# Selective scan with its decays in SBUF instead of PSUM: one change to a four-layer kernel

## The chip, the cores and the metric

The kernel runs on one core of one Trainium2 chip. The core has five engines with their own instruction streams: TensorE (PE in the rows; its weight loads are PEld), VectorE (DVE), ScalarE (ACT), GpSimd (POOL) and SyncE (SP, which here only issues transfers). They meet through semaphores. SBUF is the working memory of 128 partitions; PSUM holds eight banks of 128 x 512 float32 values, written by TensorE, read and written by VectorE and ScalarE, and not reachable for GpSimd. The metric is device time in microseconds of one execution, the median of three runs.

## The reference

Four residual layers on x of shape 4 x 256 x 256 (1024 tokens, 256 features), in float32:

```
x = x + attention(layernorm(x))            # 16 heads, 4 groups
x = x + experts(layernorm(x))              # 32 experts, top 4, and 16 small ones
x = x + mamba_pair(layernorm(x))           # two selective scans, one of them on the flipped sequence
x = x + ffn(layernorm(x))                  # weights are 16 values looked up by index: lut[idx]

# inside mamba_pair, for each direction: 512 channels, 16 states
h  = gelu(x @ w_in + b_in)
xi = silu(conv4(h @ in_w)),  z = the other half of h @ in_w
dt = softplus(low_rank(xi)),  B, C = 16 + 16 columns of xi @ xproj_w
for t in sequence:
    state = exp(dt[t] * A) * state + (dt[t] * xi[t]) * B[t]     # 512 x 16 states
    y[t]  = sum over the 16 states of state * C[t]
out = (y + D * xi) * silu(z) @ out_w
```

The change touches the scan of `mamba_pair`, and the place where the decoded weights of the last layer (`lut[idx]`) lie meanwhile.

## The kernel before, in words

The layers run one after the other. During the experts' layer VectorE decodes the looked-up weights of the last layer into `lutw`, 128 partitions x 4320 values of float32 (2160 KB), which stays in SBUF until the last layer; towards the end of the scan ScalarE and VectorE split it into a high and a low part (`table_scalar`, `table_vector`, in eight parts).

The scan (`mamba`) works on four segments (`NSEG`): two halves of 512 tokens in the forward direction, then two in the backward one. A segment has 64 steps, 256 in all. A step is one block of 128 channels (partitions) with one of the 16 states, along 512 tokens (two sequences of 256). Two steps in succession (b = 0, 1) share a row r of B and of C. Each step n passes through these stations:

- ScalarE (L2161 on) writes the decay exp(dt * A): 510 values by one exponential, and ahead of it the first column of each of the two sequences, a copy of zeros (128 x 2), which starts the state afresh. Decays lie in the three PSUM banks `da`, taken in turn by n mod 3. Before it writes, ScalarE waits until the bank is free: where GpSimd has the product of step n - 3, on that step's scan; else on VectorE's product of that step. Where the scan left the decay as it was (`stays`), the zeros are not written again.
- GpSimd (L2065 on) multiplies u by the broadcast row of B for both steps of a row in one instruction (`uB`, 128 x 1024, three buffers).
- VectorE (L2278 on) runs the scan instruction: decay times state plus uB, along 512 tokens. In 96 of the 256 steps (`on_pool`, a pattern by the step's number) the state goes to `hS` in SBUF and GpSimd multiplies it by the row of C (`hP`, behind the uB of two rows later). In the other 160 steps the state overwrites the decay in its PSUM bank, and VectorE itself multiplies it by the row of C one step later (`product`, `hV`).
- TensorE (L2387 on) adds each product hV or hP into a PSUM bank of y.

The rows of B and C are read from memory by SP's queue, which holds them in order (three and five buffers). Beside the steps each engine has its side programs: generators that yield the step at which their next piece falls due (`side_scalar`, `side_vector`, `side_tensor`). They project and convolve the next segment, compute dt, and add up the last one's output. `input_vector` is such a piece: u = dt * xi for one block of channels. The other five PSUM banks hold y (two) and what the side programs need (three).

Of the kernel before, what the change touches and what calls it, by code (L numbers as in the profile page):

```python
# [14 lines left out]
ALU = mybir.AluOpType  # L15
# [1256 lines left out]
STEPS = NSEG * SSTEP  # L1272
LASTPAIR = STEPS // PSTEP - 1
BROWS, CROWS = 3, 5
UPAIRS, CBUF, PBUF, DABUF, HBUF = 3, 4, 3, 3, 4
LATE = 4

AHEAD = 2
# [29 lines left out]
def on_pool(n):  # L1308

    return n % PSTEP % 7 in (1, 3, 5) and n % PSTEP < PSTEP - LATE  # L1310
# [57 lines left out]
def mamba(c, g, dram, wt, ws, acc, hh, hl, xn, sc, first_weights):  # L1368
# [30 lines left out]
    with ExitStack() as ctx:  # L1399
# [548 lines left out]
        def last_scalar(e):  # L1948

            yield from begin_scalar(e, NSEG - 1)  # L1950
            yield 23
            parts(e, NSEG - 1, 3)
            yield 24
            exp(e, NSEG - 1, 3)
            yield 25
            log(e, NSEG - 1, 3)
            yield 31
            keep_dt(e, NSEG - 1, 3)
            yield from table_scalar(e)

        def table_scalar(e):

            for i, p in enumerate(LPARTS):
                yield 34 + 2 * i
                e.activation(sc.lh[:, p], g.lutw[:, p], ACT.Copy).then_inc(s_lh, 1)

        def side_scalar(e, seg):
            own = first_scalar(e) if seg == 0 else middle_scalar(e, seg) if seg < NSEG - 1 else last_scalar(e)
# [9 lines left out]
        def table_vector(e, i):  # L1978
            e.wait_ge(s_lh, i + 1)
            p = LPARTS[i]  # L1980
            e.tensor_tensor(sc.ll[:, p], g.lutw[:, p], sc.lh[:, p].bitcast(F32), ALU.subtract).then_inc(s_ll, 1)

        def out_vector(e, k, m):
            e.wait_ge(s_om, KC * k + m + 1)
# [6 lines left out]

        def side_vector(e, seg):
            k = seg + 1
            yield 17 if seg else 10
            input_vector(e, seg, 2)
            if k == NSEG:
                yield 24
                out_vector(e, seg - 1, 0)
            yield 28
            input_vector(e, seg, 3)  # L2000
            if seg == 0:
                yield 51
                split_vector(e, 0)
                yield 55
                split_vector(e, 1)
                yield 58
                input_vector(e, k, 0)
                yield 59
                input_vector(e, k, 1)
                split_vector(e, 2)  # L2010
                yield 62
                split_vector(e, 3)
                return
            if k < NSEG:
                yield 33
                out_vector(e, seg - 1, 0)
            yield 42
            out_vector(e, seg - 1, 1)
            if k < NSEG:
                yield 58  # L2020
                input_vector(e, k, 0)
                yield 59
                input_vector(e, k, 1)


# [1 line left out]
        with nc.Block() as block:  # L2027
            @block.sync
            def _(e):

                for j in range(TOPK):
                    e.dma_start(sc.parts[1][:, j, :, :], dram["ys"][j * ROWS + HALF:j * ROWS + T, :]
                                .rearrange("(n p) d -> p n d", p=P)).then_inc(s_ys[TOPK + j], 16)
                first_weights()
                mamba_weights(c, dram, "bm", ws[1])
                rows = STEPS // 2
                row = lambda r, at: dram["bc"][at + r % DS:at + r % DS + 1, half_of(r // (SSTEP // 2))].broadcast_to([P, HALF])
                for i in range(rows + BEHIND):
                    if i < rows:
                        if i % (SSTEP // 2) == 0:  # L2040
                            e.wait_ge(s_bc, 16 * (i // (SSTEP // 2) + 1))
                        if i >= BROWS:
                            e.wait_ge(s_ub, i - BROWS + 1)
                        e.dma_start(RB[:, i % BROWS, :], row(i, 0)).then_inc(s_rb[i % BROWS], 16)
                    r = i - BEHIND
                    if r >= 0:
                        if r >= CROWS:
                            e.wait_ge(s_hv, vector_steps(2 * (r - CROWS) + 2))
                            e.wait_ge(s_hp, pool_steps(2 * (r - CROWS) + 2))
                        e.dma_start(RC[:, r % CROWS, :], row(r, DS)).then_inc(s_rc[r % CROWS], 16)  # L2050
# [43 lines left out]
            def _(e):  # L2094
# [66 lines left out]
                for n in range(STEPS):  # L2161
                    seg, pair, d, b, r = place(n)
                    if n % SSTEP == 0:
                        if side:
                            side.finish()
                        side = Side(side_scalar(e, seg))
                        e.wait_ge(s_A, 4)
                    if n % PSTEP < 2:
                        e.wait_ge(s_dtc, DB * seg + d + 1)
                    if n >= DABUF:  # L2170
                        if on_pool(n - DABUF):
                            e.wait_ge(s_sc, n - DABUF + 1)
                        else:
                            e.wait_ge(s_hv, vector_steps(n - DABUF + 1))
                    to, first = by_seq(da[n % DABUF][:, :]), 0 if seg < 2 else SEQ - 1
                    rest = slice(1, SEQ) if seg < 2 else slice(0, SEQ - 1)


                    stays = n >= DABUF and on_pool(n - DABUF) and place(n - DABUF)[0] // 2 == seg // 2
                    if not stays:  # L2180
                        e.activation(to[:, :, first], sc.zero[:, :], ACT.Copy).then_inc(s_da, 1)  # L2181
                    e.activation(to[:, :, rest], by_seq(dt[:, d, :])[:, :, rest], ACT.Exp,  # L2182
                                 scale=ws[seg // 2].A[:, d, r % DS:r % DS + 1]).then_inc(s_da, 2 if stays else 1)
                    if n == 0:
                        keep_dt(e, 0, 1)
                    side.advance(n % SSTEP)
# [3 lines left out]
            def _(e):  # L2190
                def product(n):
                    k, r = vector_steps(n), place(n)[4]
                    e.wait_ge(s_rc[r % CROWS], 16 * (r // CROWS + 1))
                    if k >= CBUF:
                        e.wait_ge(s_av, k - CBUF + 1)
                    e.wait_ge(s_sc, n + 1)
                    e.tensor_tensor(hV[:, k % CBUF, :], da[n % DABUF][:, :], RC[:, r % CROWS, :],  # L2197
                                    ALU.mult).then_inc(s_hv, 1)

                def gate(pair, b):  # L2200
# [77 lines left out]
                for n in range(STEPS):  # L2278
                    seg, pair, d, b, r = place(n)
                    if n % SSTEP == 0:  # L2280
                        if side:
                            side.finish()
                        side = Side(side_vector(e, seg))
                    if pair and n % PSTEP == GATE_AT:
                        for i in range(2):
                            gate(pair - 1, i)
                    e.wait_ge(s_da, 2 * n + 2)
                    e.wait_ge(s_ub, r + 1) if n else e.wait_ge(s_uf, 1)
                    way = slice(None) if seg < 2 else slice(None, None, -1)
                    a = da[n % DABUF]  # L2290
                    if on_pool(n):
                        k = pool_steps(n)
                        if k >= HBUF:
                            e.wait_ge(s_hp, k - HBUF + 1)
                        e.tensor_tensor_scan(hS[:, k % HBUF, way], a[:, way], uB[:, r % UPAIRS, b, way], 0.0,  # L2295
                                             ALU.mult, ALU.add).then_inc(s_sc, 1)
                    else:
                        e.tensor_tensor_scan(a[:, way], a[:, way], uB[:, r % UPAIRS, b, way], 0.0,  # L2298
                                             ALU.mult, ALU.add).then_inc(s_sc, 1)
                    if n and not on_pool(n - 1):  # L2300
                        product(n - 1)
                    side.advance(n % SSTEP)
# [379 lines left out]
def build(nc, dram, out):  # L2682
    with ExitStack() as ctx:
# [8 lines left out]
        g.zero = c.sb(ctx, "zero_rows", [P, XROW])  # L2692
        dram["xs"] = nc.dram_tensor("x_rows", (ROWS, XROW), F32, kind="Internal").ap()
        dram["ys"] = nc.dram_tensor("y_rows", (TOPK * ROWS, D), F32, kind="Internal").ap()
        dram["bc"] = nc.dram_tensor("bc_rows", (2 * DS, T), F32, kind="Internal").ap()

        wt = Shared()
# [54 lines left out]
        with ExitStack() as mm:  # L2752
# [4 lines left out]
                w.dtb = c.sb(mm, dr + "_dtb", [P, DB])  # L2757
            sc.wo, sc.wo_in = c.sb(mm, "w_o", [P, DB, D]), c.kept("wo_in")
            sc.yT = c.sb(mm, "y_turned", [P, 2, HALF])
            at = 0  # L2760
            def in_place(name, shape, dt=F32):
                nonlocal at
# [28 lines left out]
                out_weights(nc.sync, dram, "fm", sc)  # L2791

            hh, hl = (c.sb(mm, n, [P, KC, T], F32R) for n in ("hh", "hl"))
            xn = c.over("ln3_xn", [P, NB, D], sc.u)
            mamba(c, g, dram, wt, [wf, wb], acc, hh, hl, xn, sc, first_weights)
        finish(c, g, out, wt, acc, lh, ll)
# [69 lines left out]
```

## Time and profile before

| | us |
|---|---|
| median of three runs | 930.45 (926.12 to 932.3) |
| the profiled execution | 929.82 |
| its span, first to last instruction | 928.1 |
| stage of the scan in it | 413 to 850 |

| engine | busy us | share of the span |
|---|---|---|
| TensorE | 762.6 | 82% |
| VectorE | 762.8 | 82% |
| ScalarE | 541.6 | 58% |
| GpSimd | 658.0 | 71% |

The shares are over the whole span; the layers have different limits, so a change in one of them is read in its own stretch of time. Idle time of an engine is put down to what ended it, inferred from semaphores.

### The profile page before, as it was taken

The numbers are of one execution on the slowest core, as the hardware profiler recorded it, in microseconds if no ns is written. First come the engines' busy times: TensorE is split into PE (matmuls) and PEld (weight loads), VectorE is DVE, ScalarE is ACT, GpSimd is POOL, SyncE is SP. The second block draws the span as 40 slices with busy tenths as digits, with TensorE's granted clock in tenths as the row PEclk, the third lists the DMA queues.
The fourth block names the chain that finished last, engine by engine and source line by source line (L and its number), as shares of the span: only waits on it lengthen the run. The fifth ranks groups of instructions, "written<-read, shape, count | busy, mean of one in ns | idle before, by whom it ended". The sixth has DMA issues, their size and how long they took to land. (4 is left out here: it accounts for less than half of the span.)

```text
span 928.1 us, 13473 instructions
## 1 busy us (share of the span) xinstructions
PE 762.6 (82%) x3802; PEld 499.0 (54%) x3802; DVE 762.8 (82%) x1261; ACT 541.6 (58%) x1299; POOL 658.0 (71%) x454
## 2 busy tenths in 40 slices
PE   4889887899999993887868688786978757777998
PEld 2566655466666661435554464454645544422786
DVE  3588867678899995849989899998989989999843
ACT  1588854444444441676688776666875776552432
POOL 3178852577777871249989899899998999995000
PEclk9899998899999997998988799889998988899999
DMA  3000008699889827126556545655556555652001
GB/s 116 1 1 1 0 13 321 246 413 336 304 277 363 301 99 213 43 65 166 158 148 197 165 129 159 184 141 162 144 164 176 154 157 155 170 156 62 1 1 46
DMA packets 67347, 141.77 MB, mean 153 GB/s; under 512 B 12688, under 2 KB 23312, under 8 KB 65104
## 3 DMA queue, kind: packets, MB, share of 16 engines
q1 hardware_dynamic: 56432, 117.62, 41.2%
q0 software_dynamic: 6048, 18.59, 5.6%
q10 hardware_dynamic: 4800, 4.78, 1.5%
q8 instruction: 28, 0.46, 0.2%
q14 instruction: 39, 0.32, 0.1%
HBM read 129.92 MB, written 11.04 MB: 152 GB/s over the span
## 5 line engine op out<-in xcount | busy, mean ns | idle before, releaser
L2080 POOL TENSOR_TENSOR uB<-u,rows_B 128x1024 f32<-128x1024 f32 x127 | 298.4, 2358 | 0.1
L2298 DVE TENSOR_TENSOR_SCAN da<-da,uB 128x512 f32<-128x512 f32 x160 | 193.1, 1220 | 20.9 <-ACT da L2182 18.7
L2323 PE MATMUL ya<-ident,hV 128*128 128x128 f32 x560 | 98.7, 308 | 48.8 <-DVE hV L2197 48.6
L2090 POOL TENSOR_TENSOR hP<-hS,rows_C 128x512 f32<-128x512 f32 x96 | 122.0, 1271 | 18.7 <-DVE hS L2295 12.4
L2323 PEld LDWEIGHTS ya<-ident,hV 128*128 128x128 f32 x560 | 73.9, 157 | 100.4 <-DVE hV L2197 72.0
L2295 DVE TENSOR_TENSOR_SCAN hS<-da,uB 128x512 f32<-128x512 f32 x96 | 115.8, 1206 | 7.7 <-issue 3.9
L2197 DVE TENSOR_TENSOR hV<-da,rows_C 128x512 f32<-128x512 f32 x160 | 107.0, 670 | 0.8 <-DMA rows_C<-bc_rows 0.8
L1232 PE MATMUL gups<-wring,xT 128*128 128x448 f32 x252 | 104.9, 539 | 0.0
L2181 ACT ACTIVATE da<-zero 128x2 f32<-128x2 f32 x160 | 27.7, 173 | 128.4 <-DVE hV L2197 127.8
L1140 POOL DMA_INDIRECT xg<-x_rows,li x63 | 68.7, 1090 | 37.0 <-issue 16.5
L1147 POOL DMA_INDIRECT y_rows<-y,yi x63 | 73.9, 1173 | 21.4 <-issue 18.0
L2182 ACT ACTIVATE da<-dt,fm_A 128x510 f32<-128x510 f32 x128 | 85.1, 674 | 0.0
L2182 ACT ACTIVATE da<-dt,bm_A 128x510 f32<-128x510 f32 x128 | 84.5, 674 | 0.0
L1069 DVE SCALAR_TENSOR_TENSOR lutw<-eq,lutb,lutw 128x865 f32<-128x865 bf16 x75 | 83.5, 1113 | 0.0
L372 POOL TENSOR_TENSOR prob<-prob,ri 128x1024 f32<-128x1024 f32 x32 | 60.6, 1895 | 23.0 <-DVE ri L535 23.0
L606 ACT ACTIVATE prob<-sps,mx 128x256 f32<-128x256 f32 x128 | 59.0, 479 | 7.3 <-DVE mx L531 7.2
L1232 PEld LDWEIGHTS gups<-wring,xT 128*128 128x128 f32 x252 | 47.4, 189 | 26.8 <-issue 23.5
L2323 PEld LDWEIGHTS ya<-ident,hP 128*128 128x128 f32 x336 | 44.6, 151 | 22.7 <-issue 20.2
L2323 PE MATMUL ya<-ident,hP 128*128 128x128 f32 x336 | 55.1, 290 | 0.0
L881 ACT ACTIVATE y<-yps 128x256 f32<-128x256 f32 x63 | 24.2, 385 | 48.4 <-DMA y_rows<-y,yi 34.0
L531 DVE TENSOR_REDUCE mx<-sps 128x4 f32<-128x1024 f32 x32 | 39.1, 1222 | 13.9 <-PE sps L436 12.9
L1429 PE MATMUL side<-hh,wh_in 128*128 128x512 f32 x56 | 31.0, 553 | 14.4 <-ACT raw L1650 8.8
(423 smaller groups left out, 1687.5 us busy)
## 6 DMA issues: line engine op xcount, KB each, us to landing
rows_B<-bc_rows SPq DMA_DIRECT2D x128, 256.0 KB, 3.6
rows_C<-bc_rows SPq DMA_DIRECT2D x128, 256.0 KB, 4.3
wring<-in_moe_own SPq DMA_DIRECT2D x31, 704.0 KB, 6.4
wring<-in_moe_two SPq DMA_DIRECT2D x16, 1024.0 KB, 15.4
rows_sum<-y_rows SPq DMA_DIRECT2D x6, 512.0 KB, 8.4
lut_i<-in_lut_idx SPq DMA_DIRECT2D x1, 2160.0 KB, 8.6
x<-in_x SPq DMA_DIRECT2D x4, 256.0 KB, 3.6
x_rows<-xnw ACTq DMA_DIRECT2D x1, 1024.0 KB, 14.5
```

The source lines that it names most:

```text
L372: e.tensor_tensor(prob[:, u % NP, :, :], prob[:, u % NP, :, :], ri[:, u, :].unsqueeze(2).broadcast_to([P, GROUPS, SEQ]), ALU.mult).then_in ...
L1069: e.scalar_tensor_tensor(part, eq[:, n % 4, 0:LCH], g.lutb[:, l:l + 1], part, ALU.mult, ALU.add).then_inc(s_ad, 1)
L1140: e.indirect_dma_start(xg[:, t % XG, :], None, dram["xs"], bass.IndirectOffsetOnAxis(ap=li[:, t:t + 1], axis=0)).then_inc(s_xg[t % XG], 16)
L1147: e.indirect_dma_start(dram["ys"], bass.IndirectOffsetOnAxis(ap=ri[:, t:t + 1], axis=0), y[:, t % YB, :], None).then_inc(s_sc[t % YB], 16)
L1232: mm = e.matmul(gups[:, t % 2, 0:BOTH], xT[:, t % 2, k * P:(k + 1) * P], both[k], start=k == 0, stop=k == KC - 1)
L2080: e.tensor_tensor(uB[:, r % UPAIRS, :, :], u[:, d:d + 2, :], RB[:, r % BROWS, :].unsqueeze(1).broadcast_to([P, 2, HALF]), ALU.mult).then_i ...
L2090: e.tensor_tensor(hP[:, k % PBUF, :], hS[:, k % HBUF, :], RC[:, row % CROWS, :], ALU.mult).then_inc(s_hp, 1)
L2182: e.activation(to[:, :, rest], by_seq(dt[:, d, :])[:, :, rest], ACT.Exp, scale=ws[seg // 2].A[:, d, r % DS:r % DS + 1]).then_inc(s_da, 2 i ...
L2197: e.tensor_tensor(hV[:, k % CBUF, :], da[n % DABUF][:, :], RC[:, r % CROWS, :], ALU.mult).then_inc(s_hv, 1)
L2295: e.tensor_tensor_scan(hS[:, k % HBUF, way], a[:, way], uB[:, r % UPAIRS, b, way], 0.0, ALU.mult, ALU.add).then_inc(s_sc, 1)
L2298: e.tensor_tensor_scan(a[:, way], a[:, way], uB[:, r % UPAIRS, b, way], 0.0, ALU.mult, ALU.add).then_inc(s_sc, 1)
L2323: mm = e.matmul(ya[n % 2][:, part], at[:, part], g.ident[:, :], start=False, stop=False, is_transpose=True, skip_group_check=True)
```

## The change

Six SBUF buffers `decay` hold the decays of all steps. They lie where `lutw` lies, so `lutw` is stored to memory before the scan (`lut_rows`) and read back during the last segment into `lut_again`, over the buffers `hh` and `hl` that are no longer read then. ScalarE waits only for the scan of step n - 6, and writes the zeros for the first six steps of each direction alone, as no scan overwrites a decay any more. A scan of VectorE's own steps reads the decay from SBUF and writes its state to one of the three PSUM banks `da`, taken in turn by VectorE's own count. The due steps of `input_vector` move forward by two or three.

```diff
-UPAIRS, CBUF, PBUF, DABUF, HBUF = 3, 4, 3, 3, 4
+UPAIRS, CBUF, PBUF, DABUF, DSBUF, HBUF = 3, 4, 3, 3, 6, 4
...
         def last_scalar(e):
             yield from begin_scalar(e, NSEG - 1)
+            yield 21
+            e.wait_ge(s_z, DB * NSEG)
+            e.dma_start(sc.lutr[:, :], dram["lut_rows"]).then_inc(sc.again, 16)
             yield 23
...
-                e.activation(sc.lh[:, p], g.lutw[:, p], ACT.Copy).then_inc(s_lh, 1)
+                if i == 0:
+                    e.wait_ge(sc.again, 16)
+                e.activation(sc.lh[:, p], sc.lutr[:, p], ACT.Copy).then_inc(s_lh, 1)
...
-            yield 17 if seg else 10
+            yield 14 if seg else 10
             input_vector(e, seg, 2)
...
-            yield 28
+            yield 26
             input_vector(e, seg, 3)
...
                 first_weights()
+                e.dma_start(dram["lut_rows"], g.lutw[:, 0:LUTW]).then_inc(sc.stored, 16)
                 mamba_weights(c, dram, "bm", ws[1])
...
-                    if n >= DABUF:
-                        if on_pool(n - DABUF):
-                            e.wait_ge(s_sc, n - DABUF + 1)
-                        else:
-                            e.wait_ge(s_hv, vector_steps(n - DABUF + 1))
-                    to, first = by_seq(da[n % DABUF][:, :]), 0 if seg < 2 else SEQ - 1
+                    if n == 0:
+                        e.wait_ge(sc.stored, 16)
+                    if n >= DSBUF:
+                        e.wait_ge(s_sc, n - DSBUF + 1)
+                    to, first = by_seq(sc.decay[:, n % DSBUF, :]), 0 if seg < 2 else SEQ - 1
...
-                    stays = n >= DABUF and on_pool(n - DABUF) and place(n - DABUF)[0] // 2 == seg // 2
+                    stays = n >= DSBUF and place(n - DSBUF)[0] // 2 == seg // 2
...
-                    e.tensor_tensor(hV[:, k % CBUF, :], da[n % DABUF][:, :], RC[:, r % CROWS, :],
+                    e.tensor_tensor(hV[:, k % CBUF, :], da[k % DABUF][:, :], RC[:, r % CROWS, :],
...
-                    a = da[n % DABUF]
+                    a = sc.decay[:, n % DSBUF, :]
...
-                        e.tensor_tensor_scan(a[:, way], a[:, way], uB[:, r % UPAIRS, b, way], 0.0,
+                        k = vector_steps(n)
+                        if k >= DABUF:
+                            e.wait_ge(s_hv, k - DABUF + 1)
+                        e.tensor_tensor_scan(da[k % DABUF][:, way], a[:, way], uB[:, r % UPAIRS, b, way], 0.0,
                                              ALU.mult, ALU.add).then_inc(s_sc, 1)
...
+            sc.decay = nc.alloc_sbuf_tensor_at("decay", [P, DSBUF, HALF], F32, offset=c.at[g.lutw.name])
...
+            sc.lutr = nc.alloc_sbuf_tensor_at("lut_again", [P, LUTW], F32, offset=c.at[hh.name])
```

On ScalarE, at the first steps of the scan, the order before is this (da0 to da2 are the three PSUM banks, zero the copied zeros, fm_A the factor of the exponential):

```order
L2181 ACTIVATE da2<-zero 128x2
L2182 ACTIVATE da2<-dt,fm_A 128x2x255
L2181 ACTIVATE da0<-zero 128x2
L2182 ACTIVATE da0<-dt,fm_A 128x2x255
L1758 ACTIVATE e1_5367<-side2,fm_dtb 128x512
L1759 ACTIVATE u<-side2,fm_dtb 128x512
L2182 ACTIVATE da1<-dt,fm_A 128x2x255
```

And this is the same place after the change (all six buffers are one tensor, decay):

```order
L1768 ACTIVATE side<-e_5368 128x512
L2189 ACTIVATE decay<-dt,fm_A 128x2x255 x2
L1650 ACTIVATE raw<-side 128x2x256
L1664 ACTIVATE side<-raw,fm_cvb,fm_cvw 128x512
L2189 ACTIVATE decay<-dt,fm_A 128x2x255 x3
```

The zero copies are gone from the seventh step on: 160 of them before, 12 now; the exponentials stand alone between the side work.

On VectorE, in the second segment near its steps 14 to 17 (the order prints a scan as SCALAR_TENSOR_TENSOR; u<-side,xi is `input_vector`), before:

```order
L2298 SCALAR_TENSOR_TENSOR da2<-da2,uB 128x512
L2295 SCALAR_TENSOR_TENSOR hS<-da0,uB 128x512
L2197 TENSOR_TENSOR hV<-da2,rows_C 128x512
L1990 TENSOR_TENSOR u<-side2,xi 128x512
L2298 SCALAR_TENSOR_TENSOR da1<-da1,uB 128x512
L2295 SCALAR_TENSOR_TENSOR hS<-da2,uB 128x512
L2197 TENSOR_TENSOR hV<-da1,rows_C 128x512
```

And after:

```order
L2308 SCALAR_TENSOR_TENSOR da2<-decay_5359,uB 128x512
L2308 SCALAR_TENSOR_TENSOR da0<-decay_5359,uB 128x512
L2204 TENSOR_TENSOR hV<-da2,rows_C 128x512
L1997 TENSOR_TENSOR u<-side2,xi 128x512
L2302 SCALAR_TENSOR_TENSOR hS<-decay_5359,uB 128x512
L2204 TENSOR_TENSOR hV<-da0,rows_C 128x512
```

The order of scans and products is the same; what moved is u, which now stands three steps earlier, and the scan's first input, which is decay (decay_5359 is the one tensor of six buffers). GpSimd's order does not change.

On SP, ahead of the scan, before (w_o is the last forward weight, bm_ are the backward ones, rows_ the broadcast rows):

```order
L1355 DMA w_o<-in_fm_out_wT 128x4x256
L1345 DMA bm_cvw<-in_bm_conv_w 128x4x4
L1348 DMA bm_A<-in_bm_A_log 128x4x16
L2044 DMA rows_B<-bc_rows 128x512 x3
L2050 DMA rows_C<-bc_rows 128x512
```

And after:

```order
L1355 DMA w_o<-in_fm_out_wT 128x4x256
L2042 DMA lut_rows<-lutw 128x4320
L1345 DMA bm_cvw<-in_bm_conv_w 128x4x4
L1346 DMA bm_cvb<-in_bm_conv_b 128x4
L1347 DMA bm_dtb<-in_bm_dt_b 128x4
```

The store stands between the forward and the backward weights, ahead of all rows. The read back stands on ScalarE's queue, between two decays of the last segment.

## Rows read from the trace of the kernel before

**Rows 1.** Busy time of each engine by stage, stages named by their bounds.
```profile
core 0: us, PE busy (x) PEld busy (x) DVE busy (x) ACT busy (x) POOL busy (x), PEclk, DMA share, GB/s
413.00:850.00 437.00, 336.27 (x1500) 214.92 (x1500) 407.66 (x454) 299.47 (x607) 415.97 (x225) 0.89 0.56 157
850.00:928.00 78.00, 70.08 (x360) 55.16 (x360) 45.65 (x118) 22.68 (x40) 0.00 (x0) 0.99 0.04 14
```

**Rows 2.** Groups by line in the scan's stage: busy us, mean ns | idle before, releasers.
```profile
L2080 POOL TENSOR_TENSOR uB<-u,rows_B 128x1024 f32<-128x1024 f32 x127 | 298.4, 2358 | 0.1
L2298 DVE TENSOR_TENSOR_SCAN da<-da,uB 128x512 f32<-128x512 f32 x160 | 193.1, 1220 | 20.9 <-ACT da L2182 18.7 <-POOL uB L2080 1.6
L2090 POOL TENSOR_TENSOR hP<-hS,rows_C 128x512 f32<-128x512 f32 x96 | 122.0, 1271 | 18.7 <-DVE hS L2295 12.4 <-PE ya L2323 4.4 <-issue 2.0
L2295 DVE TENSOR_TENSOR_SCAN hS<-da,uB 128x512 f32<-128x512 f32 x96 | 115.8, 1206 | 7.7 <-issue 3.9 <-ACT da L2182 1.9 <-ACT da L2181 1.0
L2197 DVE TENSOR_TENSOR hV<-da,rows_C 128x512 f32<-128x512 f32 x159 | 106.5, 670 | 0.8 <-DMA rows_C<-bc_rows 0.8
L1990 DVE TENSOR_TENSOR u<-side,xi 128x512 f32<-128x512 f32 x14 | 9.5, 679 | 0.0
```

**Rows 3.** Who waited for whom in the stage: us in total, times, longest.
```profile
ACT da L2181 <- DVE hV L2197: 127.8, 118, 2.7
```

**Rows 4.** Instructions of tile uB: duration in ns, least, median, most.
```profile
L2298 DVE TENSOR_TENSOR_SCAN da<-da,uB x160: 1205/1221/1232, 413.9 to 848.4; 128x512 f32<-128x512 f32 x160
L2080 POOL TENSOR_TENSOR uB<-u,rows_B x127: 2334/2357/2396, 414.9 to 844.2; 128x1024 f32<-128x1024 f32 x127
L2076 POOL TENSOR_TENSOR uB<-u,rows_B x1: 1274/1274/1274, 412.5 to 412.5; 128x512 f32<-128x512 f32 x1
```

**Rows 5.** Timeline (start us, us): two POOL sums of one form, DVE beside the second.
```profile
19.82 4.51 POOL L346 TENSOR_TENSOR x<-x,bout 128x2048 f32<-128x2048 f32 x1
399.11 5.41 POOL L2063 TENSOR_TENSOR x<-x,b_out 128x2048 f32<-128x2048 f32 x1 [20.51 <-DVE conv_diag L2272]
398.87 1.29 DVE L2251 TENSOR_TENSOR hl<-acc,hh 128x512 fp32r<-128x512 f32 x2
```

**Rows 6.** Timeline: 128x128 operations of POOL, without and with DVE's sums beside them.
```profile
18.83 1.01 POOL L343 CAST selq<-ident 128x128 fp32r<-128x128 f32 x4
372.67 5.93 POOL L2059 TENSOR_SCALAR skip_diag<-ident,fm_Dv 128x128 f32<-128x128 f32 x4 [13.80 <-DMA fm_Dv<-in_fm_D]
372.92 5.21 DVE L2217 TENSOR_TENSOR x<-x,rows_sum 128x1024 f32<-128x1024 f32 x4
```

**Rows 7.** Timeline: small operations of both engines, 151.7 to 153.4 us.
```profile
151.76 0.62 POOL L1129 TENSOR_TENSOR xnw<-me,rsm 128x256 f32<-128x256 f32 x1 [0.75 <-DVE rsm L942]
152.02 0.43 DVE L946 TENSOR_TENSOR_SCAN ovend<-ones,nfl 128x32 f32<-128x32 f32 x1
152.47 0.87 POOL L1132 TENSOR_SCALAR xnw<-xnw 128x256 f32<-128x256 f32 x1
152.49 0.42 DVE L948 TENSOR_TENSOR ovb<-ovend,nfl 128x32 f32<-128x32 f32 x1
152.94 0.20 DVE L950 SCALAR_TENSOR_TENSOR dd<-ovb,e2c 128x32 f32<-128x32 f32 x1
```

**Rows 8.** ACT's zero copies, one group by line over the span.
```profile
L2181 ACT ACTIVATE da<-zero 128x2 f32<-128x2 f32 x160 | 27.7, 173 | 128.4 <-DVE hV L2197 127.8
```

**Rows 9.** Transfers (KB, us to landing), the backward A's issue, ACT's use of it.
```profile
lut_i<-in_lut_idx SPq DMA_DIRECT2D x1, 2160.0 KB, 8.6
x_rows<-xnw ACTq DMA_DIRECT2D x1, 1024.0 KB, 14.5
L1348 SPq DMA_DIRECT2D bm_A<-in_bm_A_log x1: 434/434/434, 373.1 to 373.1; - x1
400.42 0.24 ACT L2156 ACTIVATE bm_A<-bm_A 128x64 f32<-128x64 f32 x1
```

More of the change, by code:

```diff
@@ L1980, in table_vector @@
             p = LPARTS[i]
-            e.tensor_tensor(sc.ll[:, p], g.lutw[:, p], sc.lh[:, p].bitcast(F32), ALU.subtract).then_inc(s_ll, 1)
+            if i == 0:
+                e.wait_ge(sc.again, 16)
+            e.tensor_tensor(sc.ll[:, p], sc.lutr[:, p], sc.lh[:, p].bitcast(F32), ALU.subtract).then_inc(s_ll, 1)
         def out_vector(e, k, m):
@@ L2019, in side_vector @@
             if k < NSEG:
-                yield 58
+                yield 56
                 input_vector(e, k, 0)
-                yield 59
+                yield 57
                 input_vector(e, k, 1)
@@ L2694, in build @@
         dram["ys"] = nc.dram_tensor("y_rows", (TOPK * ROWS, D), F32, kind="Internal").ap()
+        dram["lut_rows"] = nc.dram_tensor("lut_rows", (P, LUTW), F32, kind="Internal").ap()
         dram["bc"] = nc.dram_tensor("bc_rows", (2 * DS, T), F32, kind="Internal").ap()
@@ L2759, in build @@
             sc.yT = c.sb(mm, "y_turned", [P, 2, HALF])
+            assert DSBUF * 4 * HALF <= c.size[g.lutw.name]
+            sc.decay = nc.alloc_sbuf_tensor_at("decay", [P, DSBUF, HALF], F32, offset=c.at[g.lutw.name])
             at = 0
@@ L2793, in build @@
             hh, hl = (c.sb(mm, n, [P, KC, T], F32R) for n in ("hh", "hl"))
+            assert c.at[hl.name] == c.at[hh.name] + c.size[hh.name]
+            sc.lutr = nc.alloc_sbuf_tensor_at("lut_again", [P, LUTW], F32, offset=c.at[hh.name])
+            c.sb(mm, "lut_rest", [P, LUTW - 2 * KC * T])
+            sc.stored, sc.again = c.kept("lut_out"), c.kept("lut_back")
             xn = c.over("ln3_xn", [P, NB, D], sc.u)
```

## The prediction, made before the changed kernel ran

> **What bounds the kernel now.** I read the stage table first [rows 1]: of the span of 928.1 us the scan of the two Mamba layers, 413 to 850 us, is 437 us. GpSimd (POOL) is busy in 415.97 of them and VectorE (DVE) in 407.66; TensorE has 336.27 and ScalarE (ACT) 299.47. Behind 850 us POOL does nothing. So a change in the scan is worth what it does to POOL and DVE, in that order.
>
> Then the groups by line in that stage [rows 2]. POOL has 127 products uB of 2358 ns and 96 products hP of 1271 ns, with 0.1 us and 18.7 us of idle time before them: POOL is the bound, and what it waits for is mostly a state of DVE (12.4 us). DVE has 160 + 96 scans (1220 and 1206 ns) and 160 products (670 ns). ACT stands idle for 127.8 us in front of the zero copies that open a decay, until DVE's product has freed the buffer [rows 3]. Against that, DVE waited for an exponential of ACT only 18.7 + 1.9 + 1.0 us [rows 2].
>
> Third, which operands the neighbours read. Every DVE instruction of the scan stage today has at most one input in SBUF: a scan reads the decay from a PSUM bank and uB from SBUF, the product reads the state from PSUM and the row from SBUF. All 127 uB products take 2334 to 2396 ns, and DVE's own 160 scans 1205 to 1232 ns [rows 4]: the two engines don't disturb each other. Elsewhere in the program there are DVE instructions with both inputs in SBUF beside a POOL instruction, and those rows look different:
> - A 128x2048 sum on POOL takes 4.51 us alone (x + bout, 19.82 us; no DVE instruction with two SBUF inputs is near it). The same form at 399.11 us takes 5.41 us; two DVE subtractions, acc and hh both in SBUF, run from 398.87 to 400.16 us [rows 5]. POOL lost 0.905 us of the 1.05 us in which they overlap; DVE lost nothing (0.69 us each, as elsewhere).
> - Four 128x128 operations of POOL take 5.93 us beside four DVE sums x + rows_sum, both operands in SBUF, of 5.21 us together; four casts of that shape, undisturbed, take 1.01 us [rows 6]. POOL moves on by one operation per DVE instruction, and its last one ends 0.47 us behind the last sum.
> - It goes the other way too: with a POOL operation begun 0.26 us earlier, a scan over 128x32 elements with both inputs in SBUF takes 0.43 us, and the 128x32 operation behind it, 0.02 us after the next POOL operation has begun, 0.42 us; the third, of like size with POOL on as well, takes 0.20 us [rows 7]. So whoever comes first makes the other wait, and POOL gives way before its own end.
>
> **The change, part by part.**
> *Scans.* All 256 scans now read decay and uB from SBUF; only their destination stays (PSUM for DVE's own steps, SBUF for POOL's). By the rows above they can no longer run beside uB and hP, whose operands all lie in SBUF. That is the term that decides. POOL's work in the stage is 298.4 + 122.0 + 2.5 (the first two uB of 1.27 us each) = 423 us; the scans are 193.1 + 115.8 = 309 us. One behind the other they make 732 us. Two things come off. Two 512-element products take 2 x 1271 = 2542 ns and one of 1024 takes 2358 ns [rows 2], so 184 ns of each POOL instruction is not work on elements and can lie beside a scan: 225 x 0.184 = 41 us. And of 1.05 us of overlap POOL lost 0.905 [rows 5], so 0.142 us goes by side by side at a handover: 225 x 0.142 = 32 us. The stage comes to 732 - 41 - 32 = 659 us against 437: **+222 us**. DVE's products (107 us) read PSUM and can go on while POOL has its turn; they are hidden, because a POOL turn (1.27 or 2.36 us) is longer than a product (0.67 us).
> The ends: nothing comes off, 732 us, +295; or POOL is slowed to half its pace while a scan runs, since a scan of 512 elements takes 1206 ns where a product of 512 takes 670 ns [rows 2], so that it may leave every second read free: 423 + 309/2 = 577 us, +140. I take the 659 between them, as it is built from the two rows that show such a meeting.
> The Trainium skill states this in "SBUF — State Buffer", section "Who interferes with whom": a DVE instruction with two SBUF inputs contends with a GpSimd instruction that reads SBUF, and whoever is first holds the shared port for its whole instruction. The rows agree on the contention, but show POOL giving way before its end and 0.14 us going by side by side; held to the letter, the rule gives the upper end, 732 us.
>
> *Six decays instead of three.* The exponentials run up to six steps ahead and wait for a scan, not for the product behind it. DVE's 21.6 us of waits for ACT can go. With no contention they would be worth at most POOL's idle time (below); beside a term of +222 us they are worth nothing, since DVE then waits for the port and ACT is far ahead.
>
> *Zero copies.* Of 160 copies of the decays' first columns 12 are left (six for each direction of time), 148 x 173 ns = 26 us less on ACT [rows 8]. ACT idles 127.8 us in front of them; value nothing. The 256 exponentials write SBUF instead of PSUM, a price that no row shows; each could lose 128/256 = 0.5 us before ACT's idle time is gone, so nothing on the path, with a saving worth nothing too.
>
> *The table's way out and back.* One store of 2160 KB on SP's queue behind the forward weights, ahead of the backward weights and all rows. Bounds: the load of the same size took 8.6 us, a 1024 KB store 14.5 us [rows 9], so 9 to 31 us. Behind it wait the backward weights, issued at 373.1 us; ACT takes them at 400.4 us [rows 9]. These 27 us are the cover; at the upper bound ACT would lose some 4 us before the scan. I take nothing, 4 us as the far end. The first exponential waits for the store as well, at 413 us, 40 us after the issue: hidden. The reload stands on ACT's queue at step 21 of the last segment and is wanted at step 34: 13 steps of 437/256 = 1.7 us are 22 us, against 9 to 31 us, and six decays are ready by then: nothing.
>
> *Side work.* The products u = dt x xi move two or three steps forward on DVE, the same number of them at 679 ns. Too early, each would wait for TensorE's sum; in the scan that wait is 0.0 us for 14 of them [rows 2]. I take nothing, and one product per segment late by a step, 4 x 1.7 = 7 us, as the far end.
>
> **Sum.** The profiled execution took 929.82 us, 1.7 us over its span and 0.6 us under the median of the three runs (930.45). 929.8 + 222 = 1151.5; I give **1150 us**.
>
> **The rivals.**
> - *No contention, faster.* A scan could be another kind of instruction than a sum or a subtraction, slow enough in reading that neither engine notices. Its place is the meeting of uB and scan; it decides if a scan beside uB still takes 1.2 us and uB 2.36 us. Then POOL's chain alone is left: of its 18.7 us of idle time before hP the 12.4 us for DVE's states go, 437 - 12.4 = 424.6 us, and the kernel takes 917 us; at the best, all 21.6 us of DVE's waits, 908 us. For it: a scan uses its inputs at half the pace of a product. Against it: the 128x32 scan with both inputs in SBUF took 0.43 us beside POOL. Chance 0.13.
> - *Half pace.* Contention by single reads: 577 us of scan, 1070 us; with the span 1020 to 1110. For it: the same pace of a scan. Against it: POOL's 128x128 operations came through once per DVE instruction, not evenly. Chance 0.18.
> - *Strictly one at a time.* 732 us of scan, 1225 us, if neither the head of an instruction nor its tail lies beside the other; 1190 to 1245. Chance 0.20. This is what the skill's rule gives; the rows of the small scans, which started before POOL's end, are against its last part.
> - *Contention, and worse or better than all these* (POOL or DVE starved by the order of requests, or a turn shared in a way not seen): 0.02.
>
> The forecast, 1110 to 1190, has 0.47. The range reaches over it, most of the strict case and the upper half of half pace: **1040 to 1240**, which leaves out 0.13 for no contention and some 0.07 at the edges. About 1% is what a measurement of this kernel tells from no change. No contention gives faster by over 1% in 0.10 and within 1% in 0.03; every other case is slower: 0.87.
>
> **What will show it.** Right: uB and the scans get longer mean times in place (uB well over 2.4 us or scans well over 1.3 us, together some 220 us more in these three groups), the product hV stays at 0.67 us, the stretch before 413 us and the 78 us at the end stay as they are, ACT's idle time grows and TensorE waits for hV and hP longer. Wrong: uB still 2334 to 2396 ns and scans still 1.2 us (then 917 us), or a POOL that is slower by half a scan and scans that are not (half pace). The store would show itself as a gap before ACT's exponential of the backward A.

## The result, and the profile after

The changed kernel takes **1194.3 us** (median of ten, 1192.2 to 1197.7) where the kernel before takes 926.9 us (median of ten, 922.0 to 932.7): a ratio of **1.288**, 95% interval 1.284 to 1.291, so it is 267 us slower. The profiled execution took 1196.9 us, its span 1195.1 us.

The stage table of the changed kernel, to be laid beside [rows 1]:

```profile
core 0: us, PE busy (x) PEld busy (x) DVE busy (x) ACT busy (x) POOL busy (x), PEclk, DMA share, GB/s
...
416.00:1117.00 701.00, 415.99 (x1499) 250.13 (x1500) 700.30 (x456) 291.19 (x458) 529.73 (x225) 0.75 0.36 101
1117.00:1195.00 78.00, 70.39 (x362) 55.24 (x360) 44.84 (x116) 22.68 (x40) 0.00 (x0) 1.00 0.04 14
```

The scan grew from 437 to 701 us, and it alone: the part behind it still takes 78 us, and the part ahead of it ends at 416 us (it ends between 410 and 418 us in all the traces taken here, so those 3 us are no finding). The bound has changed engines. DVE is busy in 700.30 of 701.00 us, up from 407.66, though it has the same instructions. POOL, busy in 95% of the stage before [rows 1], is now idle for a quarter of it.

The groups by line in that stage, to be laid beside [rows 2] (busy us, mean ns | idle before, releasers):

```profile
L2088 POOL TENSOR_TENSOR uB<-u,rows_B 128x1024 f32<-128x1024 f32 x127 | 378.2, 2978 | 69.8 <-DVE da L2308 66.1 <-PE ya L2333 3.7
L2308 DVE TENSOR_TENSOR_SCAN da<-decay,uB 128x512 f32<-128x512 f32 x160 | 377.2, 2374 | 0.7 <-ACT decay L2189 0.7
L2302 DVE TENSOR_TENSOR_SCAN hS<-decay,uB 128x512 f32<-128x512 f32 x96 | 224.7, 2340 | 0.0
L2098 POOL TENSOR_TENSOR hP<-hS,rows_C 128x512 f32<-128x512 f32 x96 | 154.1, 1606 | 93.8 <-DVE hS L2302 74.4 <-issue 19.4
...
L2204 DVE TENSOR_TENSOR hV<-da,rows_C 128x512 f32<-128x512 f32 x160 | 105.9, 662 | 0.0
```

The mean scan takes 2.36 us instead of 1.21, uB 2.98 instead of 2.36, hP 1.61 instead of 1.27; hV, which reads PSUM, is as it was. The scans gained 377.2 + 224.7 - 308.9 = 293 us, which is DVE's whole growth; the stage grew by 264, because the 29 us in which DVE had nothing to do before [rows 1] are gone too. DVE's wait for ACT, 21.6 us before, is 0.7 us: the change does what it was written to do, and pays for it.

Means hide what happens; the rows of the tile decay show a spread (ns: least, median, most), where [rows 4] showed a line:

```profile
L2308 DVE TENSOR_TENSOR_SCAN da<-decay,uB x160: 1211/2224/3352, 416.8 to 1114.4; 128x512 f32<-128x512 f32 x160
L2189 ACT ACTIVATE decay<-dt,fm_A x128: 702/710/729, 416.1 to 756.0; 128x510 f32<-128x510 f32 x128
...
L2302 DVE TENSOR_TENSOR_SCAN hS<-decay,uB x96: 1192/2226/3322, 418.9 to 1102.9; 128x512 f32<-128x512 f32 x96
```

A scan takes its old 1.2 us when POOL is out of the way (40 of them), and up to 3.35 us when it is not. How long, the changed kernel's timeline says (start us, us), DVE's first:

```profile
599.91 2.01 DVE L2308 TENSOR_TENSOR_SCAN da<-decay,uB 128x512 f32<-128x512 f32 x1
601.83 3.31 DVE L2302 TENSOR_TENSOR_SCAN hS<-decay,uB 128x512 f32<-128x512 f32 x1
605.07 0.66 DVE L2204 TENSOR_TENSOR hV<-da,rows_C 128x512 f32<-128x512 f32 x1
...
606.85 3.12 DVE L2308 TENSOR_TENSOR_SCAN da<-decay,uB 128x512 f32<-128x512 f32 x1
609.88 1.19 DVE L2302 TENSOR_TENSOR_SCAN hS<-decay,uB 128x512 f32<-128x512 f32 x1
```

POOL's in the same stretch:

```profile
599.54 1.29 POOL L2098 TENSOR_TENSOR hP<-hS,rows_C 128x512 f32<-128x512 f32 x1 [2.93 <-DVE hS L2302]
600.79 3.28 POOL L2088 TENSOR_TENSOR uB<-u,rows_B 128x1024 f32<-128x1024 f32 x1
605.28 1.27 POOL L2098 TENSOR_TENSOR hP<-hS,rows_C 128x512 f32<-128x512 f32 x1 [1.21 <-DVE hS L2302]
606.51 2.37 POOL L2088 TENSOR_TENSOR uB<-u,rows_B 128x1024 f32<-128x1024 f32 x1
```

Follow the ends. hP ends at 600.83; the scan that started beside it ends at 601.92, 1.09 us later. The uB that started during that scan ends at 604.07, 2.15 us behind the scan's end. The next scan ends at 605.14, 1.07 us behind uB's. The uB from 606.51 ends at 608.88, the scan behind it at 609.97, 1.09 us later. Over the whole stage 216 scans start during a POOL product and end 1.087 us (1.078 to 1.090 for nine in ten) after its end; 89 uB start during a scan and end 2.148 us (2.129 to 2.170) after its end, and 35 hP end 1.053 us after one. In each of these 340 meetings it is the later starter that waits. Undisturbed they take 1.21, 2.36 and 1.27 us. So 0.12 us (a scan behind a product) or 0.21 us (a product behind a scan) go by side by side, and all else of the second instruction comes after the first one's end: in these meetings the operands in SBUF are read by one engine at a time, for a whole instruction. Whether the shared part lies at the head of the second or at the tail of the first, the ends cannot tell. The Trainium skill states the rule in "SBUF — State Buffer", section "SBUF: two separate sides": of a DVE instruction with two SBUF inputs and a GpSimd instruction that reads SBUF, the one that starts first gets the shared port for its whole instruction. These rows agree, apart from the 0.12 or 0.21 us that are shared.

### The profile page after: what moved, and what is told of

Same layout as the page of the kernel before. It is cut to its first block and busy times, and to the rows that moved or that the text cites. A ratio compares the mean times of both kernels' runs of the same rounds, so it can differ in the third digit from the quotient of the medians.

```text
span 1195.1 us, 13466 instructions
## 1 busy us (share of the span) xinstructions
PE 845.1 (71%) x3802; PEld 536.4 (45%) x3802; DVE 1054.9 (88%) x1261; ACT 533.1 (45%) x1151; POOL 772.2 (65%) x454
## 5 line engine op out<-in xcount | busy, mean ns | idle before, releaser
L2088 POOL TENSOR_TENSOR uB<-u,rows_B 128x1024 f32<-128x1024 f32 x127 | 378.2, 2978 | 69.8 <-DVE da L2308 66.1
L2308 DVE TENSOR_TENSOR_SCAN da<-decay,uB 128x512 f32<-128x512 f32 x160 | 377.2, 2374 | 0.7 <-ACT decay L2189 0.7
L2333 PE MATMUL ya<-ident,hV 128*128 128x128 f32 x560 | 123.1, 361 | 234.2 <-DVE hV L2204 234.2
L2302 DVE TENSOR_TENSOR_SCAN hS<-decay,uB 128x512 f32<-128x512 f32 x96 | 224.7, 2340 | 0.0
L2098 POOL TENSOR_TENSOR hP<-hS,rows_C 128x512 f32<-128x512 f32 x96 | 154.1, 1606 | 93.8 <-DVE hS L2302 74.4
L2189 ACT ACTIVATE decay<-dt,bm_A 128x510 f32<-128x510 f32 x128 | 89.4, 716 | 116.8 <-DVE da L2308 71.5
L2189 ACT ACTIVATE decay<-dt,fm_A 128x510 f32<-128x510 f32 x128 | 87.3, 712 | 31.1 <-DVE hS L2302 15.3
L2333 PE MATMUL ya<-ident,hP 128*128 128x128 f32 x336 | 67.5, 338 | 0.0
L2329 PE MATMUL ya<-hV,ident 128*128 128x512 f32 x40 | 29.4, 840 | 25.7 <-DVE hV L2204 25.5
L1452 PE MATMUL side<-raw,conv_diag 128*128 128x512 f32 x72 | 46.2, 729 | 0.7 <-ACT side L1664 0.7
## 6 DMA issues: line engine op xcount, KB each, us to landing
lut_again<-lut_rows ACTq DMA_DIRECT2D x1, 2160.0 KB, 10.7
```

What stands on the lines that cost most here:

```text
L2088: e.tensor_tensor(uB[:, r % UPAIRS, :, :], u[:, d:d + 2, :], RB[:, r % BROWS, :].unsqueeze(1).broadcast_to([P, 2, HALF]), ALU.mult).then_i ...
L2098: e.tensor_tensor(hP[:, k % PBUF, :], hS[:, k % HBUF, :], RC[:, row % CROWS, :], ALU.mult).then_inc(s_hp, 1)
L2308: e.tensor_tensor_scan(da[k % DABUF][:, way], a[:, way], uB[:, r % UPAIRS, b, way], 0.0, ALU.mult, ALU.add).then_inc(s_sc, 1)
L2333: mm = e.matmul(ya[n % 2][:, part], at[:, part], g.ident[:, :], start=False, stop=False, is_transpose=True, skip_group_check=True)
```

## The experiments

Two theories stood at the start. **One port**: a scan whose decay and uB both lie in SBUF and a POOL product exclude each other, instruction by instruction, and DVE's order decides how much of the exclusion is covered by work that needs no port. **Something else in the change**: the table's transfers, the number of decays, the due steps, or the exponentials into SBUF. Each edit below is cut to its telling lines; lines that only follow from them, such as ScalarE's waits, are left out.

**1. The rest of the change, without the place of the decays** (`table_only`). The store, the reload and the due steps stand as in the change; decays are in PSUM as before.

```diff
+ e.dma_start(dram["lut_rows"], g.lutw[:, 0:LUTW]).then_inc(sc.stored, 16)
+ e.dma_start(sc.lutr[:, :], dram["lut_rows"]).then_inc(sc.again, 16)
- yield 17 if seg else 10
+ yield 14 if seg else 10
```

> The table's store, its reload and the earlier due steps of the side work alone; the decays stay in the three PSUM banks as before. Theory (both transfers hidden): 927 us, within 4 us of the kernel before, scans 1.2 us and uB 2.36 us. Rival (a part of the lost time is the transfers or the later side work): 935 us or more.

The other due steps move from 28, 58 and 59 to 26, 56 and 57. Measured: 933.6 us, ratio 1.0075 (1.0048 to 1.0103), 6.4 us more than before, where nothing was expected. It is 2% of the loss, but it is not nothing; two runs at the end divide it.

**2. Three decays in SBUF instead of six** (`three_sbuf`).

```diff
- UPAIRS, CBUF, PBUF, DABUF, DSBUF, HBUF = 3, 4, 3, 3, 6, 4
+ UPAIRS, CBUF, PBUF, DABUF, DSBUF, HBUF = 3, 4, 3, 3, 3, 4
```

> The change with three SBUF decays instead of six. Theory (the place of the decays is what costs, their number does not matter, as ScalarE is far ahead of a VectorE that waits for GpSimd): 1194 us, within 6 us. Rival (the deep lead of ScalarE itself does harm, by competing or by bunching its side work): faster than 1180 us; and if the lead is needed, slower than 1205 us.

Measured: 1193.5 us, ratio 1.288 (1.283 to 1.293), the change's own time. The place of the decays costs, their number neither costs nor helps.

**3. SBUF decays for POOL's 96 steps only** (`pool_steps_sbuf`). The other 160 scans read PSUM and overwrite it, as before.

```diff
- a = sc.decay[:, n % DSBUF, :]
+ a = sc.decay[:, pool_steps(n) % DSBUF, :] if on_pool(n) else da[vector_steps(n) % DABUF]
```

> Only the 96 steps whose products GpSimd makes take their decay from SBUF; VectorE's own 160 scans have it in PSUM and run in place, as before. Theory (each scan with two SBUF inputs costs a turn): 263/256 = 1.03 us for each of 96 scans, 99 us over 927: 1020 us, 1000 to 1035; the 160 PSUM scans stay at 1.2 us beside GpSimd. Rival (the place matters for the SBUF writes of ScalarE or for the scans as a whole): the PSUM scans get longer too, and the time lies near 1194. Rival of half pace: 96 x 0.6 us = 58 us, 985 us.

Measured: 1010.7 us, ratio 1.090 (1.085 to 1.094), inside the expected 1000 to 1035. In one trace the two kinds of scan stand side by side (tile uB):

```profile
L2317 DVE TENSOR_TENSOR_SCAN da<-da,uB x160: 1198/1215/1232, 417.0 to 930.0; 128x512 f32<-128x512 f32 x160
L2093 POOL TENSOR_TENSOR uB<-u,rows_B x127: 2328/2357/3308, 418.0 to 924.2; 128x1024 f32<-128x1024 f32 x127
L2314 DVE TENSOR_TENSOR_SCAN hS<-decay,uB x96: 1200/2162/3310, 418.4 to 920.4; 128x512 f32<-128x512 f32 x96
```

The same engine, in the same stage, beside the same POOL: a scan with one operand in PSUM keeps its 1.2 us, one with both in SBUF is stretched. The loss is 83.4 us for 96 scans, 0.87 us each; in the full change it is 267 us for 256, 1.04 us each. Both hold the 6.4 us of experiment 1.

**4. POOL's long turn cut in two** (`split_ub`). The change, with uB as two instructions of 128 x 512.

```diff
- e.tensor_tensor(uB[:, r % UPAIRS, :, :], u[:, d:d + 2, :], RB[...].broadcast_to([P, 2, HALF]), ALU.mult)
+ e.tensor_tensor(uB[:, r % UPAIRS, 0, :], u[:, d, :], RB[:, r % BROWS, :], ALU.mult)
+ e.tensor_tensor(uB[:, r % UPAIRS, 1, :], u[:, d + 1, :], RB[:, r % BROWS, :], ALU.mult)
```

> The change, with uB made by two GpSimd products of 128x512 instead of one of 128x1024. Theory (a turn lasts a whole instruction): the longest scans fall from 3.35 us to about 2.3 us (1.09 + 1.27), no scan near 3.3 us is left, and the time stays within 1175 to 1215 us. Rival (turns by single reads or short bursts): the longest scans stay at 3.3 us, as they then only depend on how much GpSimd reads beside them.

Measured: 1159.9 us, ratio 1.251 (1.246 to 1.256). The tile uB:

```profile
L2308 DVE TENSOR_TENSOR_SCAN da<-decay,uB x160: 1212/2220/2303, 415.2 to 1081.0; 128x512 f32<-128x512 f32 x160
L2088 POOL TENSOR_TENSOR uB<-u,rows_B x127: 1253/2182/2208, 416.1 to 1073.9; 128x512 f32<-128x512 f32 x127
```

No scan is longer than 2.30 us now, where 112 were over 2.5: the longest is about one short product (1.26) and the 1.09 us behind it. A turn is one instruction, whatever its length. The time lies 15 us under the expected range, 34 us under the change, and the trace has where: neither a scan nor a POOL product runs in 0.5 us of the scan, against 22 us in the change. Besides, there are more meetings, 255 + 254 instead of 216 + 124, so some 84 us are shared instead of 52; that pays for some 23 us (127 x 2 x 1.27 - 127 x 2.36) by which the short products take longer in all.

**5 and 6. A POOL that only writes** (`pool_writes`, `psum_pool_writes`). In the change and in the kernel before, uB and hP are filled with a constant instead of being multiplied, so these kernels leave out the products with B and, for 96 steps, with C.

```diff
- e.tensor_tensor(uB[:, r % UPAIRS, :, :], u[:, d:d + 2, :], ...)
+ e.memset(uB[:, r % UPAIRS, :, :], 0.5).then_inc(s_ub, 1)
- e.tensor_tensor(hP[:, k % PBUF, :], hS[:, k % HBUF, :], RC[:, row % CROWS, :], ...)
+ e.memset(hP[:, k % PBUF, :], 0.5).then_inc(s_hp, 1)
```

> The change, with GpSimd's products uB and hP replaced by fills with a constant of the same shape: GpSimd then writes SBUF but reads nothing there, so the scan's values are not the reference's. Theory (VectorE's second SBUF read meets GpSimd's SBUF reads): all scans back at 1.2 us, VectorE bound with 408 us of its own in the scan, 900 us, 885 to 915. Rival (a scan from two SBUF inputs, or beside any GpSimd instruction, is slow by itself): scans stay well above 1.3 us.

> The kernel before with the same fills in place of uB and hP (values not the reference's): the floor of a scan stage with GpSimd out of the way. Theory: VectorE bound as well, 408 us and its waits for ScalarE of 22 us, 905 to 925 us, some 10 to 20 us over the same fills with SBUF decays. Rival (VectorE never was late for ScalarE): equal to it within 5 us.

Measured: 902.3 us with the change (0.974, 0.969 to 0.979), 918.0 us without (0.990, 0.987 to 0.994). The tile uB in the first:

```profile
L2305 DVE TENSOR_TENSOR_SCAN da<-decay,uB x160: 1197/1216/2108, 418.3 to 822.7; 128x512 f32<-128x512 f32 x160
L2088 POOL MEMSET uB<- x127: 949/952/965, 419.3 to 815.0; 128x1024 f32 x127
L2299 DVE TENSOR_TENSOR_SCAN hS<-decay,uB x96: 1187/1195/1226, 420.4 to 814.8; 128x512 f32<-128x512 f32 x96
```

The scans still read two operands from SBUF, POOL writes as much as before, and 255 of 256 scans take 1.2 us (the one of 2.1 us meets the last real product, at the start). So POOL's reads are what collides, not its writes, and the exponentials into SBUF, the reload and the order of the steps cost no such sum. The Trainium skill's "SBUF — State Buffer", section "Who interferes with whom", says that a DVE instruction with two SBUF inputs does not contend with a GpSimd instruction that only writes SBUF; the rows agree. Beside it the pair prices what the change was after: without contention, and with its transfers, the change is 15.7 us faster than PSUM decays (two runs against three, and the slowest of the two lies 13 us under the fastest of the three).

**7 and 8. All products by DVE** (`sbuf_no_hp`, and on the kernel before, `psum_no_hp`). POOL keeps uB alone.

```diff
  def on_pool(n):
-     return n % PSTEP % 7 in (1, 3, 5) and n % PSTEP < PSTEP - LATE
+     return False
```

> The change, with all 256 products made by VectorE from PSUM (hV) and none by GpSimd (no hP). Theory (GpSimd's reads and the scans share one turn): the turn needs 128 x 2.15 + 256 x 1.09 = 554 us, and 20 to 45 us are lost between turns, so the scan takes 574 to 600 us instead of 699 and the kernel 1070 to 1095 us, although VectorE has 96 products more. Rival (VectorE's own stream is the bound, whatever GpSimd does): 96 x 0.6 = 58 us more, 1250 us.

> The control of the one above: the kernel before with all products made by VectorE. Theory (no shared turn with PSUM decays, VectorE bound): 408 + 96 x 0.6 + 10 to 25 us of waits = 475 to 490 us of scan, 965 to 985 us in all, so slower than before by 40 to 60 us where the same edit makes the changed kernel faster by over 100. Rival (same sign in both): faster than 927.

Measured: 982.2 us in PSUM (1.059, 1.054 to 1.064), as expected; in SBUF 1181.0 us (1.274, 1.269 to 1.279), a **miss** by 86 us at the least. POOL's turns had gone from 423 to 303 us and the time hardly followed. Its timeline says why, DVE's first:

```profile
604.98 1.21 DVE L2308 TENSOR_TENSOR_SCAN da<-decay,uB 128x512 f32<-128x512 f32 x1
606.11 0.67 DVE L2204 TENSOR_TENSOR hV<-da,rows_C 128x512 f32<-128x512 f32 x1
606.70 3.10 DVE L2308 TENSOR_TENSOR_SCAN da<-decay,uB 128x512 f32<-128x512 f32 x1
609.72 0.67 DVE L2204 TENSOR_TENSOR hV<-da,rows_C 128x512 f32<-128x512 f32 x1
610.31 1.21 DVE L2308 TENSOR_TENSOR_SCAN da<-decay,uB 128x512 f32<-128x512 f32 x1
```

POOL's, with what it waited for in brackets:

```profile
606.34 2.37 POOL L2088 TENSOR_TENSOR uB<-u,rows_B 128x1024 f32<-128x1024 f32 x1 [2.95 <-DVE da L2308]
611.66 2.37 POOL L2088 TENSOR_TENSOR uB<-u,rows_B 128x1024 f32<-128x1024 f32 x1 [2.95 <-DVE da L2308]
```

POOL is three rows ahead and waits for a free buffer, which the second scan of a row gives it at about 606.2. Its turn starts there, beside a product of 0.67 us; the next scan, from 606.70, waits out the rest and ends 1.09 us behind uB. The other product of the row (609.72) has no turn beside it. Per row: 5.32 us, of which neither engine holds the port in 0.73 (93 us in the stage of 688). The expectation had 20 to 45 us between turns, and a shared part for every scan and every uB; in the trace 128 of 256 scans and 3 uB have one. In DVE's one stream only the product that stands where POOL's turn begins is covered.

**9 and 10. Two products in a row** (`sbuf_no_hp_paired`, `change_paired`). If that is so, DVE's order alone must win time back: both scans of a row, then its products.

```diff
- if n and not on_pool(n - 1):
-     product(n - 1)
+ for m in (n - 1, n) if n % 2 else ():
+     if not on_pool(m):
+         product(m)
```

> The kernel in which VectorE (DVE) does all 256 products (sbuf_no_hp, 1181 us), with one thing changed: DVE issues both scans of a row and then both products, instead of scan, product, scan, product. Theory of the order: there GpSimd (POOL) is released by a scan's end, takes its turn of 2.36 us just as DVE goes to one 0.66 us product, and the scan behind it then waits out the rest; with two products in a row, 1.3 us of the turn are covered instead of 0.66, and the second scan is not blocked. A row is 2 x 1.21 + 2.36 - 0.12 + some handover = 4.6 to 4.75 us instead of 5.35; 128 rows save 77 to 96 us: 1085 to 1105. Rival: DVE's work (2 x 1.21 + 2 x 0.66 = 3.74 us) and the turn simply add up whatever the order, because POOL always catches a scan: 1165 to 1185.

> The change itself with the same order on DVE: both scans of a row, then the products of the row that are DVE's (one or two). In the changed kernel there are only some 21 us of the 699 us stage in which neither a scan nor a POOL product runs. Theory of the one port: the turns add up as before, at most these 21 us can go, 1172 to 1195. Rival, that DVE's order costs most of what lies over the forecast of turns: the 107 us of products go under POOL's turns, 1090 to 1130.

Measured: `sbuf_no_hp_paired` 1114.7 us (1.202, 1.198 to 1.205), 66 us faster than with products apart. The direction and most of the size are the order's; the result is still 10 us over the range. Its timeline, DVE's first:

```profile
605.84 1.26 DVE L2204 TENSOR_TENSOR hV<-da,rows_C 128x512 f32<-128x512 f32 x2
607.03 2.50 DVE L2308 TENSOR_TENSOR_SCAN da<-decay,uB 128x512 f32<-128x512 f32 x1
609.45 0.67 DVE L1997 TENSOR_TENSOR u<-side,xi 128x512 f32<-128x512 f32 x1
610.04 1.21 DVE L2308 TENSOR_TENSOR_SCAN da<-decay,uB 128x512 f32<-128x512 f32 x1
```

POOL's:

```profile
606.07 2.37 POOL L2088 TENSOR_TENSOR uB<-u,rows_B 128x1024 f32<-128x1024 f32 x1 [2.35 <-DVE da L2308]
```

Now 1.03 of the 1.26 us of products lie under uB (606.07 to 608.44), and the scan behind it takes 2.50 us instead of 3.10. A plain row is 0.14 us from the scan's end to POOL's start, 2.37, 1.09 behind it, and 1.12 for the second scan: 4.72 us, 604 us for 128. The stage takes 620; side work between two scans, as the u at 609.45, is the likely rest, and was not tried by itself. `change_paired` took 1177.8 us (1.271, 1.267 to 1.274), within what was expected: 16 us less than the change. There DVE has products in 160 steps only and POOL's turns are longer, and the time with the port free fell from 22 to 12 us, which is 10 of the 16.

**11 and 12. The 6.4 us of experiment 1 divided** (`transfers_only`, `dues_only`): the kernel before with the store and the reload alone, and with the earlier due steps alone. Of the two edits the second is shown.

```diff
- yield 17 if seg else 10
+ yield 14 if seg else 10
- yield 28
+ yield 26
```

> The kernel before with the table's store and reload alone; decays in PSUM and the due steps of u = dt x xi as before. The two transfers together with the earlier due steps cost 6.4 us. Theory A, the reload competes with the rows' transfers and the store with what is behind it: 931 to 935, the larger part of the 6.4 us. Theory B, the due steps alone made DVE wait for TensorE: 926 to 929.

> The kernel before with the earlier due steps of u = dt x xi alone (14, 26, 56, 57 for 17, 28, 58, 59), no transfers. Theory A (the transfers cost the 6.4 us): 926 to 929. Theory B (the due steps cost them): 931 to 935. The wait of u for TensorE should rise by some 2.5 us in either case.

Measured: 930.6 us (1.0040, 1.0018 to 1.0061) and 930.5 us (1.0039, 1.0019 to 1.0059). Neither theory alone: each costs about 4 us, and the intervals of the three runs agree with a sum. For the due steps the trace has the place, DVE's wait for TensorE's sum (us, times, longest), 11.7 us before, of which 11.5 in one wait ahead of the scan (`dues_only`):

```profile
DVE u L1990 <- PE side L1551: 15.0, 6, 11.5
```

For the transfers it has a hint: DVE's waits for rows of C rise from 0.8 to 2.2 us, in `table_only` as well, about where the reload runs. Which of the rest of the 4 us are whose stays open. No version here beats the kernel before, except those that leave work out.

## Why the prediction was right, and where it was not

**The mechanism** was right: the scans' second operand in SBUF makes scan and POOL product exclude each other, from the meeting of DVE's subtractions with POOL's sum [rows 5] and the small scans [rows 7]. Experiments 3 and 5 each show it by itself, and with 1 and 2 they leave nothing for the rest of the change but some 6 us. Its reading that POOL gives way before its own end does not hold for the scans: none of the 216 ended before the POOL product that it had met. The second small operation of [rows 7] did end, at 152.91 us, 0.43 us before the POOL operation that had begun 0.02 us ahead of it; why it could stays open. That a scan could be a harmless kind of instruction fell with the first row of the tile; half pace fell with the ends of the instructions, which are fixed to the other engine's end and not to its share.

**The size** was 44 us short, 1150 for 1194, and lay in the scan: 659 us for 699 from the first scan's start to the last one's end. The sum 423 + 309 = 732 of the two engines' work holds, since the undisturbed durations are the old ones. What came off it is this:

| term | predicted | measured |
|---|---|---|
| work that needs the port | 732 | 732 |
| shared at the turns | -41 - 32 = -73 | -(216 x 0.12 + 124 x 0.21) = -52 |
| port free, neither runs | 0 | +22 |
| stage | 659 | 702, by the trace 699 |

- *The step that failed first* was the 41 us: 184 ns of each POOL instruction "is not work on elements and can lie beside a scan", for all 225 instructions and beyond the handover of 32 us. The trace has one shared part per meeting and no second one: 0.12 us where a scan waits, 0.21 us where a product waits, however long the wait. Together the two deductions gave 73 / 225 = 0.33 us to each of POOL's turns; the trace has 52 / 225 = 0.23.
- *The second* was "they are hidden, because a POOL turn (1.27 or 2.36 us) is longer than a product (0.67 us)". A product is hidden only where it stands next in DVE's stream when a turn begins, and POOL begins where DVE's own scan releases it. In the change that left 22 us with the port free, in experiment 7 93 us. Experiments 9 and 10 took back 66 and 16 us by order alone, and experiment 4 brought the 22 us to 0.5 with shorter turns.
- *The strict rival* gave 1225. The measurement lies 31 us under it and 44 over the forecast: one at a time, for a whole instruction, was right, and so was a part that is shared. The strict case is the Trainium skill's rule to the letter.
- *Six decays*: priced at nothing beside the port, and so it is (experiment 2); 15.7 us where the port is free (experiments 5 and 6), under the upper 21.6 us.
- *Reload, store and side work* were priced at nothing, with far ends of 4 and 7 us: each costs about 4 us where DVE and POOL are otherwise unhindered (experiments 11 and 12). The store took 9.8 us, the reload 10.7, near the lower bound of [rows 9]; the way to the backward A was not what cost. Whether they cost anything in the change itself, where DVE waits for the port, was not tried.
- *Exponentials into SBUF* take 0.71 us instead of 0.67 (the tile's row above); nothing on the path, as assumed.
- *The signs to look for* held but one: the three groups were to grow by some 220 us and grew by 293 + 80 + 32 = 405. A held instruction is counted as busy, on both engines by turns; the growth of the groups is not the growth of the stage.

## What to carry to other kernels

Before a DVE operand is moved from PSUM to SBUF, count the DVE instructions that then read both inputs from SBUF and the GpSimd instructions that read SBUF in the same stretch: their times add up, less some 0.1 to 0.2 us a turn, and here two engines that were busy for 93 and 95% of a stage [rows 1] came to need 1.6 times its length. In these runs, work that needs no second SBUF operand covered a GpSimd turn only where it followed, in DVE's program, the instruction that releases GpSimd, so put all of it there; cutting the long turn in two also helped (experiment 4). In a profile the sign is an instruction whose longest duration is its shortest plus another engine's, with an end at a fixed distance behind the other's end.

## What was not expected of the hardware

- The distance behind the other's end is constant to some 0.02 us: 1.087 us for a scan of 512 elements (1.21 alone), 2.148 us for a product of 1024 (2.36 alone), 1.053 for one of 512 (1.27 alone). So 0.12 us is shared where a scan waits for a product and 0.21 us where a product waits for a scan; a POOL sum that waited for a DVE subtraction had 0.14 us [rows 5]. Whether the waiting instruction or the holding one sets this part stays open.
- A held instruction stands as busy in the trace: DVE shows 700.30 us busy of 701.00 with the instructions that took it 407.66 before. Busy time does not tell an engine that is held from one that works.
- The mean granted TensorE clock of the stage fell from 0.89 to 0.75, so more of it went by at the lower of the two levels (1.2 and 2.4 GHz); TensorE waited 234.2 us for hV ahead of its additions, 48.6 us before, and no row shows this on the path.
